# Spectral mixing weights of a four-stage image kernel: computed from their two nonzero halves on TensorE's quadrants

## The chip, the cores and the metric

The kernel runs on one core of a Trainium2 chip. The metric is the device time of one execution in microseconds; less is better.

## The reference

The input is 4 images of 32 channels and 64x64 points. Four residual stages follow each other, each `x + f(norm(x))` with a norm over each channel's image: a fixed 3x3 blur, a 3x3 shift convolution, a spectral convolution, and a deformable convolution with a sigmoid gate. The change is in the third, the spectral one:

```python
def _contract_tt(xf, a, b, c, d):
    ac, bc, cc, dc = _c(a)[0], _c(b), _c(c), _c(d)[..., 0]   # complex
    o1 = jnp.einsum('jxk,ky,bcxy->jbcxy', cc, dc, xf)
    return jnp.einsum('oi,icj,jbcxy->boxy', ac, bc, o1)

def _L2_conv_ref(x, a1, b1, c1, d1, a2, b2, c2, d2):
    x_ft = jnp.fft.rfft2(x)
    out1 = _contract_tt(x_ft[:, :, :16, :16], a1, b1, c1, d1)
    out2 = _contract_tt(x_ft[:, :, -16:, :16], a2, b2, c2, d2)
    ...  # zeros elsewhere
    return jnp.fft.irfft2(out_ft, s=(H, W))
x = x + _L2_conv_ref(_gn(x), ...)
```

So each of two halves (s = 0, 1) of 16x16 modes has a complex 32x32 matrix for every mode, made from the factors a, b, c and d, and each mode of each image is multiplied by it.

## The kernel before

The kernel is one program without a loop over tiles up to the last stage; sums and transforms are matmuls in float32. Of the spectral stage, TensorE forms the products of a and b (`AB`, 128 rows: half s by real and imaginary by 32 ranks) and of c and d (`Mt`, 256 modes), and from both the mixing weights: for each of 64 pairs of complex part and output channel one matmul over 128 rows gives 128 rows by 256 modes, where `AB` is zero outside the blocks that belong to one half. A group g is two such matmuls, 512 columns of one PSUM bank; ScalarE copies the even groups into `WM`, VectorE the odd ones, and six banks turn. Six groups (`WB`) go ahead of the row transform of the spectra (16 matmuls with `fh` into banks 0 and 1), which waits for spectra that have been swapped through device memory; 26 groups come behind it. Meanwhile 16 transfers lay the spectra from `XF` into `XB`, a zeroed array with half s on partitions 64s to 64s+63. When the weights are copied and `XB` is loaded, 256 small matmuls mix all modes; the inverse transforms and the last stage follow, each behind the one before.

Of the kernel before, what the change touches and what calls it, by code (L numbers as in the profile page):

```python
# [25 lines left out]
MX, MY, R = 16, 16, 32  # L26
M = MX * MY
S = 2
# [39 lines left out]

VT = 4
V3 = 5  # L70
WB = 6
AB_BANK = (5, 0, 1, 2, 4, 5, 6, 7)
CF = 128
XB_SP = 11
# [27 lines left out]
def build(nc, front_d, x_d, const_d, weight_d, spec_d, dense_d, out_d, table_d, u_d, mix_d, y_d, pos_d):  # L102
    with ExitStack() as ctx:
# [3 lines left out]
        def sem(name):  # L107
            return ctx.enter_context(nc.semaphore(name))
# [25 lines left out]
        PS = ctx.enter_context(nc.psum_tensor("PS", [128, 8, 512], F32))  # L134
# [9 lines left out]
        def sp(name):  # L144
            lo, hi = SPEC[name]
            return spc[:, lo:hi]
# [21 lines left out]
        def window(c, t):  # L168

            return pad_rows[:, c * CR + t // 3:c * CR + t // 3 + CR, t % 3:t % 3 + W]  # L170
# [5 lines left out]
        XF = regU[:, 0:4 * M]  # L176
        XBf = regH[:, 2048:2048 + S * B * M]
        XB = XBf.rearrange("p (c m) -> p c m", m=M)
        AB = regL[:, :].rearrange("p (n s r c) -> p n s r c", s=2, r=2, c=C)
        WM = regW[:, :].rearrange("p (m n) -> p m n", n=64)  # L180
# [9 lines left out]
        Mt = sp("b")[:, 0:M]  # L190
# [72 lines left out]
        w_done, w_copied_a, w_copied_v = sem("w_done"), sem("w_copied_a"), sem("w_copied_v")  # L263
# [37 lines left out]
        def xb_move(n):  # L301

            s, ri, b = n // 8, n // 4 % 2, n % 4
            q = ri * 2 + s
            return XB[64 * s + 32 * ri:64 * s + 32 * ri + 32, s * 4 + b, :], XF[32 * b:32 * b + 32, q * M:(q + 1) * M]

        def z_move(n):

# [200 lines left out]
        def _(eng):  # L509
# [3 lines left out]
            def copy(out, in_):  # L513
                return eng.activation(out, in_, ACT.Copy)  # L514
# [32 lines left out]
                copy(AB[64 * half:64 * half + 64, :, half, :, 4 * q:4 * q + 4].rearrange("p n r c -> p c r n"), src).then_inc(ab_copied_a, 1)  # L547

            def weights(lo, hi):
                for g in range(lo, hi, 2):  # L550
                    eng.wait_ge(w_done, g + 1)
                    copy(WM[:, :, 2 * g:2 * g + 2].rearrange("p m n -> p n m"),
                         PS[:, 2 + g % 6, :].rearrange("p (n m) -> p n m", n=2)).then_inc(w_copied_a, 1)

            eng.wait_ge(pad_zeroed, 1)
            normalise(1, Xr, into_pad)
# [11 lines left out]
            for q in range(1, 8):  # L568
                ab_copy(q, AB_BANK[q], 0)
            weights(0, WB)  # L570
            eng.wait_ge(f_done, 1)
            xf = XF.rearrange("p (n y) -> p n y", y=MY)
            copy(xf[:, :, 0:8], PS[:, 0, :].rearrange("p (y n) -> p n y", y=8)).then_inc(f_copied_a, 1)
            weights(WB, 32)
            for g in range(0, 8, 2):
                eng.wait_ge(mix_done, g + 1)
                copy(MIX[:, :, g // 2, 0:8, :].rearrange("p r y o -> p y r o"),
# [32 lines left out]
            for t in range(3, T, 4):  # L610
                for j in range(t - 3, t + 1):
                    copy_patch(j)
                if t in IMAGES_AT:
                    n = 2 * IMAGES_AT.index(t)
# [147 lines left out]
        def _(eng):  # L762
# [43 lines left out]
            for kx in (1, 2):  # L806
                link(band_part(tv, kx))
                ins = eng.tensor_tensor(bands, bands, band_term, ALU.add)
# [4 lines left out]
            for c in range(CH):  # L813
                eng.wait_ge(x_loaded[c // 2], 16)
                ins = eng.bn_stats(stats[:, c, :], X[:, c * CW:(c + 1) * CW])
# [8 lines left out]
            for c in range(CH):  # L824
# [3 lines left out]
                ins = eng.bn_stats(stats[:, c, :], xs)  # L828
# [11 lines left out]
            gain = WEIGHT["lng"][0]  # L840
            eng.tensor_scalar(wgt[:, gain:gain + 2], wgt[:, gain:gain + 2], -1.0, None, ALU.mult).then_inc(bias_ready, 1)
            def weights(lo, hi):
                for g in range(lo + 1, hi, 2):
                    eng.wait_ge(w_done, g + 1)
                    eng.tensor_copy(WM[:, :, 2 * g:2 * g + 2].rearrange("p m n -> p n m"),
                                    PS[:, 2 + g % 6, :].rearrange("p (n m) -> p n m", n=2)).then_inc(w_copied_v, 1)

            add_conv()
            moments(2)
# [12 lines left out]
            eng.tensor_copy(Mt[:, :], PS[:, 3, 0:M]).then_inc(m_copied, 1)  # L862
            weights(0, WB)
            eng.wait_ge(f_done, 2)
            xf = XF.rearrange("p (n y) -> p n y", y=MY)
            eng.tensor_copy(xf[:, :, 8:16], PS[:, 1, :].rearrange("p (y n) -> p n y", y=8)).then_inc(f_copied_v, 1)
            weights(WB, 32)
            for g in range(1, 8, 2):
                eng.wait_ge(mix_done, g + 1)
                eng.tensor_copy(MIX[:, :, g // 2, 8:16, :].rearrange("p r y o -> p y r o"),  # L870
# [4 lines left out]
            for c in range(CH):  # L875
# [3 lines left out]
                ins = eng.bn_stats(stats[:, c, :], xs)  # L879
# [7 lines left out]
            for c in range(CH):  # L887
# [4 lines left out]
                for t in range(TAPS - V3 + 1, TAPS):  # L892
                    ins = eng.scalar_tensor_tensor(out=pc, in0=window(c, t), scalar=w("dw", t, t + 1), in1=pc,
                                                   op0=ALU.mult, op1=ALU.add)
# [181 lines left out]
        def _(eng):  # L1076
            def mm(out, lhsT, rhs, start=True, stop=True):
                return eng.matmul(out, lhsT, rhs, start=start, stop=stop)  # L1078
# [60 lines left out]
            def weights(lo, hi):  # L1139

                for g in range(lo, hi):
                    if g >= 6:
                        eng.wait_ge((w_copied_a, w_copied_v)[g % 2], (g - 6) // 2 + 1)
                    for n in range(2):
                        ins = mm(PS[:, 2 + g % 6, n * M:(n + 1) * M], AB[:, 2 * g + n].rearrange("p s r c -> p (s r c)"), Mt)
                    ins.then_inc(w_done, 1)

            eng.wait_ge(taps_made, TAPS - VT + TAPS - V3)
            for c in range(CH):
# [5 lines left out]
                for t in range(TAPS - VT):  # L1155
                    ins = mm(PS[:, c, :], taps[:, 1, t, :], window(c, t), t == 0, t == TAPS - VT - 1)
# [12 lines left out]
            for g in range(8):  # L1169
# [3 lines left out]
                for n in range(4):  # L1173
                    t = 4 * g + n
                    ins = eng.transpose(PS[:, t_bank(g), n * 128:(n + 1) * 128], regU[:, t * 128:(t + 1) * 128], ident)
# [13 lines left out]
            for kx in range(MX):  # L1189
                for g in range(4):  # L1190
                    ins = mm(PS[32 * g:32 * g + 32, 3, kx * MY:(kx + 1) * MY], c_v[:, kx, :], d_v[:, g, :])
# [3 lines left out]
            eng.wait_ge(m_copied, 1)  # L1195
            weights(0, WB)
            eng.wait_ge(wk_loaded, 64)
            for y in range(MY):
                ins = mm(PS[:, y // 8, (y % 8) * 64:(y % 8) * 64 + 64], Wk[:, y, :], k("fh"))
                if y % 8 == 7:  # L1200
                    ins.then_inc(f_done, 1)

            weights(WB, 32)
            eng.wait_ge(w_copied_a, 16)
            eng.wait_ge(w_copied_v, 16)
            eng.wait_ge(xb_loaded, 16 * XB_SP)
# [1 line left out]
            for n in range(64):  # L1208
                for j in range(4):
                    m = ((n // MY) * 4 + j) * MY + n % MY  # L1210
                    ins = mm(PS[32 * j:32 * j + S * B, n // 8, (n % 8) * 64:(n % 8) * 64 + 64], XB[:, :, m], WM[:, m, :])
# [7 lines left out]
            for q in range(16):  # L1219
                ins = mm(PS[:, q // 2, (q % 2) * 256:(q % 2) * 256 + 256], Yh[:, q, :], k("fi2"))  # L1220
# [55 lines left out]
            for t in range(T):  # L1276
# [3 lines left out]
                if t in IMAGES_AT:  # L1280
                    n = 2 * IMAGES_AT.index(t)
# [6 lines left out]
            for g in range(len(GROUPS)):  # L1288
                to = sum(GROUPS[0:g + 1]) * 2 * DQ // 128
# [149 lines left out]
def constants():  # L1439
    c = np.zeros((P, CONST_W), np.float64)  # L1440

    def put(name, a):
        lo, hi = CONST[name]
        c[:a.shape[0], lo:hi] = a.reshape(a.shape[0], hi - lo)

    two_pi = 2 * np.pi
    put("ident", np.eye(128))
    ky, pos = np.arange(MY), np.arange(W)
    ang = two_pi * np.outer(pos, ky) / W
    fw = np.zeros((2, W, 2, 2, MY))  # L1450
    for r in range(2):
        fw[r, :, 0, r], fw[r, :, 1, r] = np.cos(ang), -np.sin(ang)
    put("fw", fw.reshape(128, 64))
    rows = (2 * np.arange(T)[None, :] + np.arange(2)[:, None]).reshape(-1)
    kx = np.arange(MX)[None, :] - MX * np.arange(S)[:, None]
    ang = two_pi * rows[:, None, None] * kx[None] / H
    fh = np.zeros((2, H, 2, S, MX))
    fh[0, :, 0], fh[0, :, 1], fh[1, :, 0], fh[1, :, 1] = np.cos(ang), -np.sin(ang), np.sin(ang), np.cos(ang)
    put("fh", fh.reshape(128, 64))
    ang = two_pi * kx[:, :, None] * np.arange(H) / H  # L1460
    ang = ang.reshape(S, 4, 4, H).transpose(0, 2, 1, 3)
    fi1 = np.zeros((S, 4, 2, 4, 2, H))
    fi1[:, :, 0, :, 0], fi1[:, :, 1, :, 0] = np.cos(ang), -np.sin(ang)
    fi1[:, :, 0, :, 1], fi1[:, :, 1, :, 1] = np.sin(ang), np.cos(ang)
    put("fi1", fi1.reshape(64, 128))
    twice = np.where(ky == 0, 1.0, 2.0)[:, None] / (H * W)
    ang = two_pi * np.outer(ky, pos) / W
    fi2 = np.zeros((4, 2, MY, 4, W))
    for h in range(4):
        fi2[h, 0, :, h], fi2[h, 1, :, h] = twice * np.cos(ang), -twice * np.sin(ang)  # L1470
    put("fi2", fi2.reshape(128, 256))
    asign = np.zeros((S, 2, MX, S, 2, 2, 2, C))
    for s, rin, row, ri, ro in np.ndindex(S, 2, 2, 2, 2):
        imag, sign = factor(row, ri, ro)
        asign[s, rin, :, s, row, ri, ro] = sign * (-1 if rin and not imag else 1)
    put("asign", asign.reshape(64, 512))
    dsign = np.ones((S, 2, R, S, 2, MY))
    dsign[:, 1, :, :, 0] = -1
    put("dsign", dsign.reshape(128, 64))
    put("entry0", np.broadcast_to(np.repeat(np.arange(B) * ENT + WP + 1, TAPS), (P, Q)))  # L1480
    p, t, b, tap, a = np.ogrid[0:P, 0:max(GROUPS), 0:B, 0:TAPS, 0:2]
    y = 2 * t + p // W + tap // 3 - 1 + 0 * b
    xx = p % W + tap % 3 - 1 + 0 * b + 0 * t
    put("base", np.where(a == 0, y, xx).reshape(P, -1))
    centre = np.eye(C) - 1.0 / C
    c1 = np.zeros((4, C, B, C))
    for q in range(4):
        c1[q, :, q % 2] = centre
    put("c1", c1.reshape(P, P))
    c2 = np.zeros((4, C, B, C))  # L1490
    for q, b in enumerate((2, 2, 2, 3)):
        c2[q, :, b] = centre
    put("c2", c2.reshape(P, P))
    put("cpl", np.kron(np.eye(B), centre))
    put("ones", np.kron(np.eye(B), np.full((C, C), 1.0 / C)))
    put("eps", np.full((P, 1), EPS))
    return c.astype(np.float32)
# [126 lines left out]
```

## Time and profile before

| what | value |
|---|---|
| median of 3 runs | 929.23 us (927.81 to 929.69) |
| the profiled execution: its own time | 932.12 us |
| the profiled execution: span from first to last instruction | 929.8 us |
| busy: TensorE, VectorE, ScalarE, GpSimd | 83%, 75%, 62%, 45% of the span |
| chain that ended last, by engine | PE 65%, DVE 14%, ACT 6%, DMA 6%, issue 4% |
| mean granted clock of TensorE | 0.933 of full speed |

A span runs from the first to the last instruction, and times below are counted from its start. PE is TensorE's matmuls, PEld its weight loads, DVE VectorE, ACT ScalarE, POOL GpSimd, SP SyncE. One float32 matmul shows as two records. All matmuls but the transposes are made by one helper (L1078) and all of ScalarE's copies by another (L514), so that rows are told apart by their tiles: the buffers are named by their memory, regL for `AB`, regW for `WM`, spc for `Mt`, regU for `XF`, regH for `XB`. The chain of waits is followed back from the last instruction; "issue" in it is time in which an engine waited for nothing that the profile shows.

### The profile page before, as it was taken

How to read it: one execution, taken by the hardware profiler on the slowest of the kernel's cores; microseconds unless marked ns; L12 is line 12 of the kernel's file. 1: busy time of each engine (PE TensorE's matmuls, PEld its weight loads, DVE VectorE, ACT ScalarE, POOL GpSimd, SP SyncE). 2: the span in 40 equal slices, each digit the busy share in tenths (PEclk: the TensorE clock that was granted, in tenths of full speed). 3: DMA queues.
4: the chain of work that ended last, by engine and by line, in shares of the span. 5: the costliest groups of instructions: out<-in, count | busy, mean ns of one | idle time of the engine just before them, and what ended most of it. 6: DMA issues, size and time to landing. Idle time of an engine off the chain costs nothing.

```text
span 929.8 us, 24694 instructions
## 1 busy us (share of the span) xinstructions
PE 774.8 (83%) x9654; PEld 486.1 (52%) x9654; DVE 698.1 (75%) x972; ACT 579.6 (62%) x766; POOL 416.1 (45%) x439
## 2 busy tenths in 40 slices
PE   6798788037969942899999999999999999999996
PEld 6645477014449931455555555555555555555553
DVE  3687424008937691988998998998998998999986
ACT  1513524002143342988888888888888888888884
POOL 6000010000010027577676677677676676677640
PEclk9899979657979975999999999999999999999999
DMA  5100410350005488568868868768768778777750
GB/s 174 62 0 1 90 36 3 46 90 0 1 10 161 115 240 232 155 188 232 236 183 239 228 186 250 213 192 246 210 199 248 201 201 249 202 202 249 198 163 13
DMA packets 97170, 142.82 MB, mean 154 GB/s; under 512 B 42704, under 2 KB 81200, under 8 KB 92544
## 3 DMA queue, kind: packets, MB, share of 16 engines
q1 hardware_dynamic: 84240, 114.53, 43.3%
q0 software_dynamic: 12448, 25.35, 10.3%
q10 hardware_dynamic: 432, 2.21, 0.6%
q8 instruction: 38, 0.62, 0.3%
q14 instruction: 12, 0.10, 0.0%
HBM read 109.01 MB, written 14.68 MB: 133 GB/s over the span
## 4 chain that ended last, share of the span: by engine, by line
PE 65%; DVE 14%; ACT 6%; DMA 6%; SPq 4%; issue 4%; DVEq 0%; ACTq 0%
PE PS L1078 61%; DVE regH L968 4%; ACT regL L672 3%; DVE regL L1016 3%; DVE X L786 2%; PE PS L1357 2%; DVE regW L1016 2%; PE PS L1256 1%; SPq L363 1%; DMA mix_swap<-regU 1%; ACT PAD L521 1%; DMA regW<-y_swap 1%; DMA u_swap<-regU 1%; PE PS L1087 1%; DMA regH<-u_swap 1%
## 5 line engine op out<-in xcount | busy, mean ns | idle before, releaser
L471 POOL DMA_INDIRECT regW<-patch_table,regW x384 | 384.4, 1001 | 132.6 <-issue 107.3
L1078 PE MATMUL PS<-regL 64*128 64x384 f32 x1152 | 227.3, 509 | 18.2 <-DMA regW<-taps 17.6
L1016 DVE SCALAR_TENSOR_TENSOR regW<-regW,PS 128x768 f32<-128x768 f32 x192 | 180.3, 953 | 33.5 <-PE PS L1078 33.3
L1016 DVE SCALAR_TENSOR_TENSOR regL<-regL,PS 128x768 f32<-128x768 f32 x192 | 178.6, 953 | 34.9 <-PE PS L1078 34.6
L672 ACT ACTIVATE regL<-regW,spc 128x768 f32<-128x768 f32 x192 | 174.1, 926 | 47.2 <-PE PS L1078 31.4
L672 ACT ACTIVATE regW<-regW,spc 128x768 f32<-128x768 f32 x192 | 169.9, 926 | 26.7 <-PE PS L1078 23.1
L1078 PEld LDWEIGHTS PS<-regL 64*128 64x128 f32 x1152 | 101.2, 188 | 90.7 <-issue 20.6
L1078 PE MATMUL PS<-regL,regW 64*128 64x384 f32 x384 | 87.9, 535 | 34.9 <-DVE regL L1016 21.1
L1078 PE MATMUL PS<-regL,spc 128*32 128x128 f32 x2560 | 110.4, 277 | 0.2 <-DVE regL L1016 0.2
L1078 PEld LDWEIGHTS PS<-regL,spc 128*32 128x32 f32 x2560 | 80.4, 109 | 52.2 <-issue 50.6
L968 DVE TENSOR_REDUCE regH<-regW 128x192 f32<-128x768 f32 x64 | 96.6, 1510 | 0.0
L1078 PEld LDWEIGHTS PS<-regW,spc 128*32 128x32 f32 x2304 | 63.7, 109 | 54.0 <-issue 44.1
L1078 PE MATMUL PS<-regW,spc 128*32 128x128 f32 x2304 | 89.5, 277 | 0.7
L514 ACT ACTIVATE regL<-PS 128x512 f32<-128x512 f32 (+3 forms) x88 | 45.6, 569 | 66.2 <-PE PS L1256 37.5
L1078 PE MATMUL PS<-PAD,taps 128*128 128x512 f32 x144 | 68.5, 633 | 10.4 <-ACT PAD L521 10.4
L1078 PEld LDWEIGHTS PS<-regL,regW 64*128 64x128 f32 x384 | 28.9, 184 | 66.5 <-DVE regL L1016 36.8
L456 POOL MEMSET regU<- 128x4544 f32 x1 | 3.9, 3884 | 130.4 <-PE PS L1078 130.4
L965 DVE TENSOR_TENSOR regW<-regW 128x768 f32<-128x768 f32 x64 | 62.0, 968 | 0.0
L464 POOL COPY regW<-regW 128x36 uint32 (+1 forms) x32 | 6.8, 211 | 107.4 <-DMA patch_table<-regL 73.7
L1078 PEld LDWEIGHTS PS<-PAD,taps 128*128 128x128 f32 x144 | 29.1, 204 | 47.8 <-issue 40.9
L659 ACT ACTIVATE regL<-regL,spc 128x1536 f32<-128x1536 f32 x32 | 50.0, 1563 | 2.2 <-DMA regL<-positions 2.2
L663 ACT ACTIVATE regL<-regL 128x1536 f32<-128x1536 f32 x32 | 47.0, 1470 | 0.0
(122 smaller groups left out, 794.0 us busy)
## 6 DMA issues: line engine op xcount, KB each, us to landing
regW<-positions SPq DMA_DIRECT2D x32, 1536.0 KB
regL<-positions SPq DMA_DIRECT2D x64, 288.0 KB
patch_table<-regL SPq DMA_DIRECT2D x35, 256.0 KB, 3.2
regW<-patch_table,regW POOLq DMA_INDIRECT x384
regL<-positions SPq DMA_DIRECT2D x64, 96.0 KB
regW<-taps SPq DMA_DIRECT2D x64, 88.0 KB
regL<-taps SPq DMA_DIRECT2D x32, 160.0 KB
regL<-taps SPq DMA_DIRECT2D x32, 144.0 KB
```

What stands on the lines that cost most here:

```text
L363: eng.dma_start(pos_rows[n * 128:n * 128 + 128], pos_of(n)).then_inc(stored, 16)
L471: eng.indirect_dma_start(G[:, u, q * 128:(q + 1) * 128], None, table_d, bass.IndirectOffsetOnAxis(ap=slot[:, u, q:q + 1], axis=0)).then_in ...
L514: return eng.activation(out, in_, ACT.Copy)
L659: eng.activation(xs_b[:, u, :], xs_b[:, u, :], ACT.Abs, bias=dn("qx")).then_inc(xdist_ready, 1)
L663: eng.activation(xs_b[:, u, :], xs_b[:, u, :], ACT.Relu, bias=1.0, scale=-1.0).then_inc(xhat_ready, 1)
L672: eng.activation(hat_of(u, s), ys_of(u, s), ACT.Relu, bias=dn("row", s % WJ, s % WJ + 1)).then_inc(e_ready, 1)
L786: link(eng.scalar_tensor_tensor(out=xr, in0=window(c, t), scalar=w("k1", t, t + 1), in1=xr, op0=ALU.mult, op1=ALU.add))
L965: return eng.tensor_tensor(gc, gc, weights.unsqueeze(2).broadcast_to([P, 4 * n, C]), ALU.mult)
L968: eng.tensor_reduce(s.rearrange("p (q c) -> p q c", c=C), g.rearrange("p (q n c) -> p q c n", n=4, c=C), AX.X, ALU.add).then_inc(summed, p ...
L1016: eng.scalar_tensor_tensor(out=e, in0=e, scalar=1.0, in1=PS[:, 2 * v:2 * v + 2, 0:GN], op0=ALU.min, op1=ALU.mult).then_inc(z_ready, 1)
L1078: return eng.matmul(out, lhsT, rhs, start=start, stop=stop)
L1357: ins = eng.transpose(PS[:, 7, n * 128:(n + 1) * 128], Smh[:, u, n * 128:(n + 1) * 128], ident)
```

## The change

Each mixing weight is now made from the 64 rows of one half alone. A matmul takes 64 rows (half s) and 64 columns of `AB` and 128 of the 256 modes. For the first 128 modes half s lands on partitions 64s to 64s+63 as before, in one PSUM bank; for the other 128 modes the halves are swapped, half 0 on partitions 64 to 127, in the next bank. These are the four combinations of row half and column half of TensorE's array. A group is now four pairs and two banks, there are 16 groups, three turn, and three (`WB`) go ahead of the row transform; ScalarE copies the first bank of every group, VectorE the second. 64 matmuls of 128 rows by 256 columns become 256 of 64 rows by 128 columns. The spectra follow: the columns of `fh` are permuted on the host, and each transfer to `XB` moves two blocks of 128 numbers a row to two places where it moved one of 256.

```diff
--- before.py
+++ after.py
@@ -68,7 +68,7 @@
 
 VT = 4
 V3 = 5
-WB = 6
+WB = 3
 AB_BANK = (5, 0, 1, 2, 4, 5, 6, 7)
 CF = 128
 XB_SP = 11
@@ -302,7 +302,8 @@
 
             s, ri, b = n // 8, n // 4 % 2, n % 4
             q = ri * 2 + s
-            return XB[64 * s + 32 * ri:64 * s + 32 * ri + 32, s * 4 + b, :], XF[32 * b:32 * b + 32, q * M:(q + 1) * M]
+            rows = XBf[64 * s + 32 * ri:64 * s + 32 * ri + 32, b * M + s * (M // 2):b * M + s * (M // 2) + M // 2]
+            return row_blocks(rows, 2, 4 * M + (M // 2) * (1 - 2 * s), M // 2), XF[32 * b:32 * b + 32, q * M:(q + 1) * M].rearrange("p (k n) -> p k n", k=2)
 
         def z_move(n):
 
@@ -547,10 +548,10 @@
                 copy(AB[64 * half:64 * half + 64, :, half, :, 4 * q:4 * q + 4].rearrange("p n r c -> p c r n"), src).then_inc(ab_copied_a, 1)
 
             def weights(lo, hi):
-                for g in range(lo, hi, 2):
+                for g in range(lo, hi):
                     eng.wait_ge(w_done, g + 1)
-                    copy(WM[:, :, 2 * g:2 * g + 2].rearrange("p m n -> p n m"),
-                         PS[:, 2 + g % 6, :].rearrange("p (n m) -> p n m", n=2)).then_inc(w_copied_a, 1)
+                    copy(WM[:, 0:M // 2, 4 * g:4 * g + 4].rearrange("p m n -> p n m"),
+                         PS[:, 2 + 2 * (g % 3), :].rearrange("p (n m) -> p n m", n=4)).then_inc(w_copied_a, 1)
 
             eng.wait_ge(pad_zeroed, 1)
             normalise(1, Xr, into_pad)
@@ -571,7 +572,7 @@
             eng.wait_ge(f_done, 1)
             xf = XF.rearrange("p (n y) -> p n y", y=MY)
             copy(xf[:, :, 0:8], PS[:, 0, :].rearrange("p (y n) -> p n y", y=8)).then_inc(f_copied_a, 1)
-            weights(WB, 32)
+            weights(WB, 16)
             for g in range(0, 8, 2):
                 eng.wait_ge(mix_done, g + 1)
                 copy(MIX[:, :, g // 2, 0:8, :].rearrange("p r y o -> p y r o"),
@@ -840,10 +841,10 @@
             gain = WEIGHT["lng"][0]
             eng.tensor_scalar(wgt[:, gain:gain + 2], wgt[:, gain:gain + 2], -1.0, None, ALU.mult).then_inc(bias_ready, 1)
             def weights(lo, hi):
-                for g in range(lo + 1, hi, 2):
+                for g in range(lo, hi):
                     eng.wait_ge(w_done, g + 1)
-                    eng.tensor_copy(WM[:, :, 2 * g:2 * g + 2].rearrange("p m n -> p n m"),
-                                    PS[:, 2 + g % 6, :].rearrange("p (n m) -> p n m", n=2)).then_inc(w_copied_v, 1)
+                    eng.tensor_copy(WM[:, M // 2:M, 4 * g:4 * g + 4].rearrange("p m n -> p n m"),
+                                    PS[:, 3 + 2 * (g % 3), :].rearrange("p (n m) -> p n m", n=4)).then_inc(w_copied_v, 1)
 
             add_conv()
             moments(2)
@@ -864,7 +865,7 @@
             eng.wait_ge(f_done, 2)
             xf = XF.rearrange("p (n y) -> p n y", y=MY)
             eng.tensor_copy(xf[:, :, 8:16], PS[:, 1, :].rearrange("p (y n) -> p n y", y=8)).then_inc(f_copied_v, 1)
-            weights(WB, 32)
+            weights(WB, 16)
             for g in range(1, 8, 2):
                 eng.wait_ge(mix_done, g + 1)
                 eng.tensor_copy(MIX[:, :, g // 2, 8:16, :].rearrange("p r y o -> p y r o"),
@@ -1139,10 +1140,15 @@
             def weights(lo, hi):
 
                 for g in range(lo, hi):
-                    if g >= 6:
-                        eng.wait_ge((w_copied_a, w_copied_v)[g % 2], (g - 6) // 2 + 1)
-                    for n in range(2):
-                        ins = mm(PS[:, 2 + g % 6, n * M:(n + 1) * M], AB[:, 2 * g + n].rearrange("p s r c -> p (s r c)"), Mt)
+                    if g >= 3:
+                        eng.wait_ge(w_copied_a, g - 2)
+                        eng.wait_ge(w_copied_v, g - 2)
+                    for n in range(4):
+                        for swapped in (0, 1):
+                            for s in range(S):
+                                rows, to = slice(64 * s, 64 * s + 64), 64 * (s ^ swapped)
+                                ins = mm(PS[to:to + 64, 2 + 2 * (g % 3) + swapped, n * 128:(n + 1) * 128],
+                                         AB[rows, 4 * g + n, s].rearrange("p r c -> p (r c)"), Mt[rows, swapped * 128:swapped * 128 + 128])
                     ins.then_inc(w_done, 1)
 
             eng.wait_ge(taps_made, TAPS - VT + TAPS - V3)
@@ -1200,7 +1206,7 @@
                 if y % 8 == 7:
                     ins.then_inc(f_done, 1)
 
-            weights(WB, 32)
+            weights(WB, 16)
             eng.wait_ge(w_copied_a, 16)
             eng.wait_ge(w_copied_v, 16)
             eng.wait_ge(xb_loaded, 16 * XB_SP)
@@ -1456,7 +1462,12 @@
     ang = two_pi * rows[:, None, None] * kx[None] / H
     fh = np.zeros((2, H, 2, S, MX))
     fh[0, :, 0], fh[0, :, 1], fh[1, :, 0], fh[1, :, 1] = np.cos(ang), -np.sin(ang), np.sin(ang), np.cos(ang)
-    put("fh", fh.reshape(128, 64))
+    place = np.zeros((128, 2, S, MX))
+    for half in range(S):
+        for j in range(MX):
+            x = (j + half * MX // 2) % MX
+            place[:, :, half, j] = fh.reshape(128, 2, S, MX)[:, :, half if x < MX // 2 else 1 - half, x]
+    put("fh", place.reshape(128, 64))
     ang = two_pi * kx[:, :, None] * np.arange(H) / H
     ang = ang.reshape(S, 4, 4, H).transpose(0, 2, 1, 3)
     fi1 = np.zeros((S, 4, 2, 4, 2, H))
```

## Rows read from the trace of the kernel before

**Rows 1.** The chain of waits through the spectral stage: start us, us, what.

```profile
119.17 30.68 PE PS L1078 x132
...
151.86 3.53 PE PS L1078 x236
155.39 1.27 issue
```

**Rows 2.** Groups of instructions by shape, whole span: count, busy us, mean ns, idle before.

```profile
L1078 PE MATMUL PS<-regL 64*128 64x384 f32 x1152 | 227.3, 509 | 18.2 <-DMA regW<-taps 17.6 <-DVE regL L1016 0.6
...
L1078 PE MATMUL PS<-spc,regL 128*128 128x256 f32 x128 | 30.1, 399 | 1.5 <-ACT regL L514 1.5
...
L514 ACT ACTIVATE regW<-PS 128x512 f32<-128x512 f32 x18 | 18.0, 1001 | 43.0 <-PE PS L1078 43.0
L845 DVE COPY regW<-PS 128x512 f32<-128x512 f32 x16 | 16.6, 1039 | 15.2 <-PE PS L1078 15.2
...
L1078 PE MATMUL PS<-spc 64*32 64x128 f32 x256 | 7.6, 270 | 0.0
```

**Rows 3.** Busy time of each engine in a stretch; PEclk is the granted clock.

```profile
126.00:130.50 4.50, 4.50 (x14) 3.64 (x14) 1.38 (x2) 1.05 (x1) 2.72 (x5) 0.55 0.20 51
```

## The prediction

> Where the change acts TensorE sets the pace. Once the swapped spectra have landed, the chain of waits stays on TensorE for 30.68 us, the row transform and then 26 groups of mixing weights [rows 1]; the evictions of these groups, 1.00 us on ScalarE and 1.04 us on VectorE, fill only about half of their engines' time [rows 2], and mixing starts at 151.86 us. Everything behind it is serial, so what is gained there should reach the end.
>
> Before, 128 records of 256 columns kept TensorE busy for 30.1 us, about 0.24 us each [rows 2]. The change makes 512 records of 128 columns on quadrants. Small tiles overlap in this kernel: 256 records on 64x32 tiles took 7.6 us, 0.030 us each, and the 1152 records of 64 rows by 384 columns took 227.3 us, 0.20 us each, though each lasts 0.51 us [rows 2]. At 0.030 us the 416 records behind the transform need 12.5 us at full clock.
>
> Two things keep some of that. The clock is at half until about 130.5 us [rows 3], so that by then some three of the 13 new groups are done rather than five. From there each group is also evicted by both engines, about 1.07 us with its wait: ten to eleven groups bring the last eviction to about 143 us instead of 151.75, a gain of 8 to 9 us. Mixing already stalls on "issue", 1.27 us after 236 records [rows 1]; four times as many weight records ahead of it should add one such stall, 1 to 1.5 us. The spectra's loads come in smaller pieces but were over by about 136 us, ahead of the weights. The early weights lie in a wait for a transfer and give nothing.
>
> Sum: 929.2 - 8.7 + 1.3, about 921.8 us.
>
> Slower it gets if the quadrants don't overlap by rows and by columns together: 13 groups of 32 records at about 0.054 us with only two at once, plus stalls, would be 22.5 us for 22.5 and more, ending near 933 us.
>
> I predict 921.8 us, between 918.0 and 927.0; chances 0.85 faster, 0.06 within 0.2%, 0.09 slower.

## The result, and the profile after

| | before | changed |
|---|---|---|
| median of 18 runs each | 928.72 us (925.55 to 932.67) | 924.95 us (923.09 to 927.95) |
| ratio, changed to before | | 0.9953, 95% interval 0.994 to 0.9967 |
| the profiled execution: its own time, span | 932.12 us, 929.8 us | 924.09 us, 921.7 us |
| records of the weights, and TensorE busy with them | 128, 30.1 us | 512, 18.4 us |
| packets of instructions, 100 to 170 us | 7 | 10 |

The kernel is faster by 0.3 to 0.6%, about 4.4 us by the ratio and 3.8 us between the medians, where 7.4 were forecast. The two profiled executions are 8.1 us apart by their spans, which is more than the timed runs bear out: the one of before, 932.12 us, lies near the upper end of what the 18 runs span. What follows therefore counts from a common point, the first weight record behind the row transform (126.05 us before, 126.28 us after).

The chain of waits of the changed kernel through the spectral stage (start us, us, what; answers to [rows 1]):

```profile
119.27 10.76 PE PS L1079 x96
130.02 0.02 issue
130.04 14.28 ACT regW L515 x12
144.32 0.10 issue
144.42 1.64 PE PS L1079 x102
146.06 1.70 issue
147.76 1.98 PE PS L1079 x128
149.74 1.76 issue
151.50 1.98 PE PS L1079 x128
153.48 1.48 issue
154.96 1.98 PE PS L1079 x128
156.94 2.03 issue
158.97 0.63 PE PS L1079 x26
```

The chain stays on TensorE for 10.76 us, not 30.68, and then runs through twelve evictions (copies of the weights out of PSUM) on ScalarE that follow each other every 1.19 us: the weights are now paced by these copies. Mixing starts at 144.42 us in place of 151.86, 7.4 us earlier. Then it stalls four times where the kernel before stalled three times (1.27, 1.75 and 1.48 us), and the first stall comes after 102 records and not after 236. The second and third stall of the kernel before, and its last eviction, in its own chain:

```profile
158.63 1.75 issue
162.37 1.48 issue
164.40 0.70 DVE regU L870
```

In the changed kernel the last eviction of mixing ends at 160.33 us, against 165.10 us before: 4.8 us of the 7.4 are left.

Groups of instructions of the changed kernel (whole span; count, busy us, mean ns, idle before; answers to [rows 2]):

```profile
L515 ACT ACTIVATE regW<-PS 128x512 f32<-128x512 f32 x18 | 20.5, 1324 | 33.5 <-PE PS L1079 33.5
L846 DVE COPY regW<-PS 128x512 f32<-128x512 f32 x16 | 19.2, 1369 | 3.4 <-PE PS L1079 3.4
L1079 PE MATMUL PS<-spc,regL 64*64 64x128 f32 x512 | 18.4, 294 | 2.0 <-ACT regL L515 1.5
```

The quadrants do overlap: 512 records of 0.29 us each fit into 18.4 us, 0.036 us apart with the waits in between. The eviction records, 1.00 and 1.04 us before, have become 1.32 and 1.37 us; ScalarE's means include two shorter copies of the last stage, without which they are 1.05 us before and 1.41 us now.

Busy time by stretch (us, PE, PEld, DVE, ACT, POOL, granted clock, DMA share, GB/s; the first line answers to [rows 3]):

```profile
126.20:130.00 3.80, 3.80 (x73) 3.72 (x76) 2.02 (x2) 1.34 (x1) 2.14 (x4) 0.50 0.16 37
130.00:133.00 3.00, 3.00 (x105) 2.81 (x102) 2.96 (x3) 2.96 (x3) 0.78 (x2) 0.97 0.40 89
133.00:136.00 3.00, 2.83 (x96) 2.37 (x87) 3.00 (x4) 3.00 (x4) 0.00 (x0) 1.00 0.15 34
142.35:144.30 1.95, 0.00 (x0) 0.00 (x0) 1.95 (x2) 1.95 (x2) 0.00 (x0) 1.00 0.00 0
```

As before the clock is at half until about 130 us; from 133 us on both evicting engines are busy all of the time and TensorE no longer is. In the last of these stretches they copy alone, with TensorE and the DMA engines idle, and the copies that begin in it (142.9 and 143.0 us) still take 1.38 and 1.34 us (the last two of each engine; ns, shortest, median and longest):

```profile
L515 ACT ACTIVATE regW<-PS x2: 1384/1388/1392, 141.8 to 142.9; 128x512 f32<-128x512 f32 x2
L846 DVE COPY regW<-PS x2: 1337/1342/1346, 141.8 to 143.0; 128x512 f32<-128x512 f32 x2
```

### The profile page after: what moved, and what is told of

Read it like the earlier page. It is cut to its first block, busy times and chain, and to the rows that moved or that the text cites. A ratio compares the mean times of both kernels' runs of the same rounds, so it can differ in the third digit from the quotient of the medians.

```text
span 921.7 us, 25475 instructions
## 1 busy us (share of the span) xinstructions
PE 761.9 (83%) x10038; PEld 475.8 (52%) x10038; DVE 700.6 (76%) x972; ACT 581.8 (63%) x766; POOL 415.8 (45%) x439
## 4 chain that ended last, share of the span: by engine, by line
PE 66%; DVE 14%; ACT 7%; DMA 6%; issue 3%; SPq 3%; DVEq 0%; ACTq 0%
PE PS L1079 62%; DVE regH L969 4%; ACT regL L673 2%; DVE X L787 2%; DVE regL L1017 2%; PE PS L1363 2%; ACT regW L515 2%; DVE regW L1017 2%; PE PS L1262 2%; SPq L364 1%; DMA mix_swap<-regU 1%; ACT PAD L522 1%; DMA regW<-y_swap 1%; DMA u_swap<-regU 1%; ACT regH L515 1%
## 5 line engine op out<-in xcount | busy, mean ns | idle before, releaser
L472 POOL DMA_INDIRECT regW<-patch_table,regW x384 | 383.9, 1000 | 132.7 <-issue 107.3
L1079 PE MATMUL PS<-regL 64*128 64x384 f32 x1152 | 227.9, 510 | 15.9 <-DMA regW<-taps 15.9
```

Of the source, the lines that this page charges most:

```text
L472: eng.indirect_dma_start(G[:, u, q * 128:(q + 1) * 128], None, table_d, bass.IndirectOffsetOnAxis(ap=slot[:, u, q:q + 1], axis=0)).then_in ...
```

## The experiments

All times below count from the first weight record behind the row transform ("weights": up to the first record of mixing; "mixing": from there to the end of its last eviction). A gap is a stretch of "issue" in which TensorE stands still between records of mixing.

| kernel | weights, us | mixing, us | both, us | gaps in mixing |
|---|---|---|---|---|
| before | 25.81 | 13.24 | 39.05 | 3 |
| before, evictions in the changed form | 25.77 | 12.69 | 38.46 | 3 |
| changed | 18.14 | 15.91 | 34.05 | 4 |
| changed, a second execution | 18.13 | 15.87 | 34.00 | 4 |
| changed, half as many weight matmuls | 18.04 | 13.51 | 31.55 | 3 |
| changed, contiguous evictions | 14.58 | 12.82 | 27.40 | 3 |
| changed, stream moved by 32 records | 18.10 | 13.58 | 31.68 | 3 |

### Half as many weight matmuls

```diff
-for n in range(4):
+for n in (0, 2):
...
-  mm(PS[to:to + 64, ..., n * 128:(n + 1) * 128], AB[rows, 4 * g + n, s]..., Mt[rows, swapped * 128:swapped * 128 + 128])
+  mm(PS[to:to + 64, ..., n * 128:(n + 2) * 128], AB[rows, 4 * g + n, s]..., Mt[rows, 0:256])
```

> The changed kernel, with each pair of 128-column quadrant matmuls issued as one of 256 columns: 128 matmuls in place of 256 for the same streamed columns. (The pairs are not those of the real weights: what the kernel computes is changed, no stage is left out.) Theory, instruction supply: mixing runs faster than TensorE's instructions arrive, and the 416 weight records ahead of it use up what has been fetched; with 208 of them mixing starts at the same time (about 144.4 us), but runs over 200 records before its first issue gap where the changed kernel ran 102, has three gaps and not four, and takes from its first record to its last eviction 13 to 14 us where the changed kernel takes 15.9; the ratio to the kernel before is about 0.993. Rival, mixing is slower for a reason of its own (the weights' or the spectra's new places, the clock): 15.9 us and four gaps as in the changed kernel, ratio 0.995.

Measured: 922.44 us, ratio 0.9935 (0.9912 to 0.9959). Matmul records of mixing in the timeline (start us, us, engine, what, idle before and its end):

```profile
144.90 4.82 PE L1079 MATMUL PS<-regW,regH 128*8 128x64 f32 x230 [2.27 <-ACT regW L515]
150.15 1.98 PE L1079 MATMUL PS<-regW,regH 128*8 128x64 f32 x128 [0.43 <-issue]
153.60 1.98 PE L1079 MATMUL PS<-regW,regH 128*8 128x64 f32 x128 [1.48 <-issue]
157.06 0.62 PE L1079 MATMUL PS<-regW,regH 128*8 128x64 f32 x26 [1.47 <-issue]
```

The gap after 102 records is gone and mixing is 2.4 us shorter, as the theory of the instruction stream wants, although its first records ran partly at half clock (0.71 granted from 144.9 to 150.0 us), which by itself gives the instructions more time to arrive. The weights take as long as with twice the matmuls (18.04 against 18.14 us), so the number of TensorE's matmuls doesn't pace them.

### Contiguous evictions

```diff
-copy(WM[:, 0:M // 2, 4 * g:4 * g + 4].rearrange("p m n -> p n m"),
+copy(regW[:, g * 1024:g * 1024 + 512].rearrange("p (n m) -> p n m", n=4),
...
-eng.tensor_copy(WM[:, M // 2:M, 4 * g:4 * g + 4].rearrange("p m n -> p n m"),
+eng.tensor_copy(regW[:, g * 1024 + 512:g * 1024 + 1024].rearrange("p (n m) -> p n m", n=4),
```

> The changed kernel, with each eviction of the mixing weights written as 512 contiguous numbers a row where the layout wants single numbers 256 bytes apart. (The weights then stand in wrong places for mixing: what is computed is changed, no work is left out.) Theory, the weights' stretch is paced by two evictions at a time of 1.19 us each, which are long for their scattered writes: an eviction takes 0.6 to 0.7 us, the groups follow each other at TensorE's 0.9 us, and the last eviction ends 2 to 3 us earlier, near 141.5 us in place of 144.3; as the weights' records pass faster, the issue gaps of mixing stay or grow by up to 1 us. Rival, TensorE's quadrants set the pace and the evictions only follow: groups stay 1.19 us apart and mixing starts at 144.4 us as before.

Measured: mixing starts 14.58 us after the first weight record in place of 18.14, 3.6 us earlier where 2 to 3 were expected. The total, 1918.43 us, says nothing: with weights in wrong places the last stage works on other offsets and takes its other branch (1152 gathers from the patch table where the changed kernel makes 384). The trace up to mixing can be read. The evictions by group:

```profile
L846 DVE COPY regW<-PS 128x512 f32<-128x512 f32 x16 | 11.1, 692 | 6.8 <-PE PS L1079 6.8
L515 ACT ACTIVATE regW<-PS 128x512 f32<-128x512 f32 x18 | 10.7, 597 | 37.9 <-PE PS L1079 37.9
```

Two of ScalarE's evictions in a row, and the matmul records of the weights and of mixing, in its timeline:

```profile
137.68 0.60 ACT L515 ACTIVATE regW<-PS 128x512 f32<-128x512 f32 x1 [0.28 <-PE PS L1079]
138.55 0.60 ACT L515 ACTIVATE regW<-PS 128x512 f32<-128x512 f32 x1 [0.28 <-PE PS L1079]
125.64 13.71 PE L1079 MATMUL PS<-spc,regL 64*64 64x128 f32 x416
140.22 3.42 PE L1079 MATMUL PS<-regW,regH 128*8 128x64 f32 x230 [0.87 <-ACT regW L515]
144.77 1.98 PE L1079 MATMUL PS<-regW,regH 128*8 128x64 f32 x128 [1.12 <-issue]
148.23 1.98 PE L1079 MATMUL PS<-regW,regH 128*8 128x64 f32 x128 [1.48 <-issue]
151.69 0.62 PE L1079 MATMUL PS<-regW,regH 128*8 128x64 f32 x26 [1.48 <-issue]
```

Evictions of 0.60 and 0.69 us no longer pace the weights; groups follow each other at 0.87 us, which is TensorE's own pace for 32 records: it runs through all 416 without a gap, and the evictions wait for it. That bears out the theory on the evictions. What I expected of the gaps failed: with the same 416 weight records, run in less time, mixing runs through the boundary at 102 and has three gaps. So it isn't the number of records ahead that makes the fourth gap.

### A warm pause ahead of mixing

```diff
+eng.wait_ge(f_copied_a, 1)
+for _ in range(24):
+    mm(PS[:, 0, :], ident, X[:, 0:512])
 for n in range(64):
```

> The changed kernel, with 24 matmuls of 128 rows by 512 columns into an idle bank between the weights and mixing, 48 records that keep TensorE at work for about 10 us. Theory, instruction supply: instructions are fetched meanwhile, so that mixing behind the pause takes from its first record to its last eviction about 13 us, with three issue gaps, as in the kernel before (13.2 us), and the kernel is only about 7.5 us slower than the changed one for 10.3 us of pause. Rival, mixing is slower for a reason of its own: 15.9 us with four gaps, and the kernel is slower by all of the pause.

Measured: 944.80 us in a single execution. The pause was mis-sized, 22.2 us from its first record to the first of mixing. Mixing behind it took 13.66 us with gaps of 1.13, 2.03 and 0.18 us, its last part at a lower clock (0.72 granted from 174 to 180 us); the kernel was 19.9 us slower than the changed one, 2.3 less than the pause. So three gaps and a shorter mixing came as the theory of the instruction supply expected. The DMA view of the 21 us from 146 to 167 us shows nothing at all on any queue:

```profile
DMA packets 0, 0.00 MB, mean 0 GB/s; under 512 B 0, under 2 KB 0, under 8 KB 0
```

A page of instructions (16 KB, one packet) had come at 145.1 us, just behind the wait for the evictions; the next came at 167.9 us. So TensorE's stream was fetched one page ahead and no further in 22 us.

### The eviction's form alone, in the kernel before

```diff
-copy(WM[:, :, 2 * g:2 * g + 2].rearrange("p m n -> p n m"), PS[:, 2 + g % 6, :].rearrange("p (n m) -> p n m", n=2))
+copy(WM[:, 0:M // 2, 2 * g:2 * g + 4].rearrange("p m n -> p n m"), PS[:, 2 + g % 6, :].rearrange("p (n m) -> p n m", n=4))
...
```

(VectorE's copy likewise, into the other 128 modes.)

> The kernel before, with each eviction of the mixing weights written in the changed kernel's form, four blocks of 128 numbers and not two of 256, the engines still taking turns. (The weights then stand in wrong places for mixing: what is computed is changed, no work is left out.) The changed kernel's eviction records last 1.4 us, those of the kernel before 1.05 us. If the two engines evicting at the same time lengthen them, the records here stay at 1.05 us; if the new form of the writes does, they last 1.3 to 1.4 us here too. Mixing still starts near 151.9 us either way.

Measured: 932.03 us in a single execution, and the evictions by group:

```profile
L514 ACT ACTIVATE regW<-PS 128x512 f32<-128x512 f32 x18 | 18.0, 1001 | 43.5 <-PE PS L1078 43.5
L845 DVE COPY regW<-PS 128x512 f32<-128x512 f32 x16 | 16.6, 1038 | 15.2 <-PE PS L1078 15.2
```

They are as long as in the kernel before. The new form doesn't lengthen them; what is left is that both engines now write scattered numbers at the same time, where in turns their records overlapped by at most 0.2 us at either end.

### The instruction stream moved by 32 records

Packets on the instruction queue from 130 us to the last gap, by the DMA view (us; a run of mixing begins where a gap ends):

| kernel | packets | runs of mixing begin |
|---|---|---|
| changed | 132.7, 138.8, 145.4, 148.9, 152.5, 156.5 | 144.4, 147.8, 151.5, 155.0, 159.0 |
| changed, contiguous evictions | 132.0, 135.6, 139.1, 142.4, 145.9, 149.4 | 140.2, 144.8, 148.2, 151.7 |
| changed, half as many weight matmuls | 134.1, 141.3, 147.8, 151.3, 154.7 | 144.9, 150.2, 153.6, 157.1 |

Each gap ends 2.3 to 2.6 us behind a packet, and no two packets come closer than 3.3 us, while mixing runs the 128 records of a page in 1.98 us. In the changed kernel no packet comes between 138.8 and 145.4 us, and the one at 145.4 comes 1.0 us after mixing has begun. In the two others, which have no gap after 102 records, a packet came before TensorE's last wait for the copies: at 139.1 us, where that wait began at 139.4, and at 141.3 us, where it began at 142.6. That led to this edit:

```diff
 weights(0, WB)
+for _ in range(16):
+    mm(PS[0:1, 0, 0:1], ident[:, 0:1], ident[:, 0:1])
 eng.wait_ge(wk_loaded, 64)
```

> The changed kernel, with 16 matmuls of one column (32 records) added while TensorE waits for the swapped spectra ahead of the row transform; they write a bank that the row transform overwrites, and move every later instruction 32 records along in the stream. In the changed kernel each gap in mixing ends about 2.4 us after a packet of 16 KB on the instruction queue, one for every 128 records, and no packet moves from 138.8 to 145.4 us, while TensorE waits for the last evictions. Theory, a page of the instruction stream is requested late because its request falls into that wait: with the boundary one group of weights earlier the request comes before the wait, a packet moves between 140 and 143 us, mixing runs through its first boundary (now after about 70 records) and has three gaps in place of four, and from its first record to its last eviction takes about 14.2 us in place of 15.9; the ratio to the kernel before goes from 0.995 to about 0.9935. Rival, mixing stalls for a reason that has nothing to do with where the pages fall: four gaps, 15.9 us and a ratio of 0.995.

Measured: 921.56 us, ratio 0.9900 (0.9865 to 0.9936). Matmul records of mixing:

```profile
145.52 2.98 PE L1079 MATMUL PS<-regW,regH 128*8 128x64 f32 x198 [2.30 <-ACT regW L515]
149.56 1.98 PE L1079 MATMUL PS<-regW,regH 128*8 128x64 f32 x128 [1.06 <-issue]
153.29 1.98 PE L1079 MATMUL PS<-regW,regH 128*8 128x64 f32 x128 [1.75 <-issue]
157.30 1.07 PE L1079 MATMUL PS<-regW,regH 128*8 128x64 f32 x58 [2.02 <-issue]
```

The instruction queue from 139 to 145 us (packets, MB, share of 16 engines):

```profile
q8 instruction: 1, 0.02, 1.4%
```

TensorE waits as long for the evictions (2.30 against 2.12 us), but the packet comes ahead of that wait, at 143.1 us, a little later than expected and 1.0 us after the wait of the last group of weights had ended (142.1 us); mixing runs 198 records before its first gap. It takes 13.58 us, 2.3 less than in the changed kernel and less than the 14.2 expected. Sixteen useless matmuls in a wait make the kernel faster: the interval overlaps that of the changed kernel timed beside it (0.9921 to 0.9968), but all four runs, 919.23 to 922.51 us, lie below all seven of that kernel, 922.75 to 926.59 us.

### The changed kernel again

> The changed kernel itself, beside the run above on the same chip. If the account of the trace holds, a second execution shows mixing starting about 18.1 us after the first weight record behind the row transform, four issue gaps and 15.9 us of mixing, with no instruction packet during the wait for the last evictions; the ratio is within 0.994 to 0.997. If the gaps are chance, their number or places differ from those of the first trace.

Measured: 924.47 us, ratio 0.9944 (0.9921 to 0.9968); weights 18.13 us, mixing 15.87 us, and the four gaps at the same records (1.69, 2.02, 1.48 and 1.75 us). No packet came between 136.9 and 143.5 us; mixing began at 142.76 us. The gaps aren't chance. Elsewhere the two executions differ: in this one the spectra came back 1.7 us earlier, and the way from the last store of the patch table to VectorE's first sum of the last stage on the chain of waits took 45.9 us against 43.5.

## Why the prediction was right about what sets the pace and too large in its gain

The forecast was 921.8 us, from 8.7 us gained by an earlier start of mixing and 1.3 us lost in it; measured were 924.95 us. The outcome, 4.4 us or 0.47% (0.33 to 0.6%), is the difference of two things. Mixing of the spectra starts 7.7 us earlier after the row transform (18.1 us in place of 25.8), because its weights no longer wait for TensorE but for their copies out of PSUM. And mixing itself takes 2.7 us longer (15.9 in place of 13.2), because TensorE waits once more for its own instructions. Together the two stretches went from 39.05 to 34.05 us, 5.0 us by this pair of traces. Another pair gave 38.46 and 34.00 us, 4.5 us: the kernel before with only its copies' form altered, and the changed kernel again; the timed ratio says 4.4. Of the 7.4 us of the forecast, 1.0 is missing because the weights took longer than thought, and 1.4 because mixing did.

**The quadrants overlap: right.** The forecast took 0.030 us a record from smaller tiles of the same kernel. The quadrant matmuls of one group, 32 records, took 0.87 us where nothing held them up (0.027 us a record), against a mean of 0.29 us for one. The strongest counter-case, only two quadrants at once with no gain in the weights at all, didn't come about.

**The evictions then set the pace: right in kind, a little short in size.** A group of weights was put at 1.07 us, the single eviction of before with its wait. It took 1.19 us; over the twelve groups that the copies paced the difference makes 1.4 us, and the last copy ended at 144.3 us where about 143 were forecast. The copies before were also put at about half of their engines' time, where 1.05 us every 1.73 us is 61%. The records of the copies grew from 1.05 us to 1.4 us once ScalarE and VectorE copied at the same time, where they had taken turns. With the copies' new form alone in the kernel before, they still took 1.05 us, so the form isn't it; with contiguous writes, at the same time and next to the same matmuls, they took 0.60 and 0.69 us, so that doing it together costs nothing by itself. Nor are matmuls or transfers beside them the reason: the last copy on each engine ran with TensorE and the DMA engines idle and still took 1.38 and 1.34 us. What is long is two engines writing single numbers 256 bytes apart at once; why the two hold each other up stays open. With contiguous writes the weights' stretch fell from 18.1 to 14.6 us, which shows that the copies pace it. The Trainium skill, TensorEngine Tiling (Array Packing), section "PSUM Bottleneck", says that after a fourfold speedup of TensorE the copies out of PSUM may become the limit. This case's trace agrees, and at a twofold speedup already: the weights of four pairs took TensorE 1.73 us before and 0.87 us after, against 1.19 us of copies.

**One more stall in mixing: the count right by luck, the size and the reason wrong.** The forecast put 1 to 1.5 us on it and blamed the fourfold number of weight records ahead. Mixing became 2.7 us longer: the new gap is 1.70 us, and the other three sum to 5.27 us where they had been 4.50. And the number of records isn't the reason: with contiguous copies the same 416 records ran ahead of mixing, faster, and the fourth gap was gone (mixing 12.8 us). What matters is where a page boundary of the instruction stream falls. TensorE's instructions come in packets of 16 KB (pages), each 128 records of mixing, and one page ahead: during a pause of 22 us at full work ahead of mixing, only the next page was fetched, 1.0 us into it. Packets came no closer than 3.3 us, and mixing runs a page in 1.98 us, so that a page that isn't there yet costs a gap of 1 to 2 us. In the changed kernel the page needed after 102 records came at 145.4 us, 1.0 us after TensorE's wait for the last copies had ended, not during it. With half as many weight matmuls and with contiguous copies it came before that wait, and there was no gap after those records. With 32 records of one-column matmuls put into an earlier wait, which moves the boundaries by one group, the packet came at 143.1 us, ahead of the wait, the gap was gone, mixing took 13.6 us, and the kernel took 921.56 us, ratio 0.990 (0.9865 to 0.9936), where the changed kernel beside it took 924.47 us, ratio 0.9944 (0.9921 to 0.9968). Why the request comes only after the wait stays open: counted at 128 records a page, TensorE had by then run 26 records of the page ahead of it.

The Trainium skill, Runtime: NRT & Kernel Launch, section "Instruction fetch mechanics", says that instructions are refilled in blocks of 16 KiB, that the memory for them is two such lines (its first paragraph gives TensorE 128 KiB), filled strictly in sequence, and that the fetch is hidden because dispatch is slower than the fill. The traces agree with the size of a block (10 packets, 0.16 MB) and, with one page ahead, fit two lines better than 128 KiB; that the fetch is hidden they contradict, with four gaps of 1.5 to 2 us in 15.9 us.

**The half clock: right.** Before, the granted clock was 0.55 from 126.0 to 130.5 us; after, 0.50 from 126.2 to 130.0 us and 0.97 behind it. It rose to full at about the same time and until then held the first groups back in both.

**The spectra's loads stay out of the way: right.** In twice as many pieces, the loads that lay the spectra out for mixing were issued until 135.5 us and landed about 2 us later, 7 us before mixing began.

**What is gained reaches the end: right within what can be told.** Between the two profiled executions another 3.3 us separate the ends of mixing and of the kernel. The timed runs don't bear that out (3.8 us between medians), and a second execution of the changed kernel differed from its first by 2.4 us on the way into the last stage alone. How much of those 3.3 us the change brings wasn't settled; the interval of the ratio leaves at most about 1 us for it.

## What to carry to other kernels

When TensorE's work is packed onto quadrants, price the copies out of PSUM as they will run then: both engines at once, with their real write pattern. And where many small matmuls run through 128 records in less than the 3.3 us that lay at least between two packets here, look for issue gaps at even distances in the trace: the instruction stream may then be the limit, and whether the first page is there depended here on where its boundary fell against the last long wait. A few idle records in a wait can move it.

## What the runs showed of the hardware that had not been expected

- ScalarE and VectorE, both writing single float32 numbers 256 bytes apart at the same time, slowed each other: 1.05 us for 512 numbers a row in turns, 1.4 us a record and 1.19 us a copy together; contiguous, 0.60 and 0.69 us together.
- TensorE's instruction pages came at least 3.3 us apart, one ahead, and none came during a wait of 2.1 us although 26 records of the page ahead of it, counted at 128 a page, had run.
- Sixteen one-column matmuls in an idle stretch took 2.9 us off the median, 924.47 to 921.56 us.
